# A pre-norm attention and ternary FFN layer: GpSimd taken out of the last two attention blocks, and the tail rearranged

## The chip, the cores and the metric

One core of a Trainium2 chip. The metric is the device time of one execution in microseconds. Engines as the profile names them: PE (TensorE, with PEld for its weight loads), DVE (VectorE), ACT (ScalarE), POOL (GpSimd), SP (the queue that issues DMAs).

## The reference

One transformer layer on x of 2048 tokens by 256, all in fp32:

```python
x = x + attn(layernorm(x), W_attn, W_out, b_out)     # 16 query heads of 16, 4 kv heads (v of 64), RoPE, softmax(q k / 4) v
x = x + ffn(layernorm(x), w1, w2, w3)

def _quantize(w):                                    # ternary weights
    gamma = jnp.mean(jnp.abs(w))
    return jnp.clip(jnp.round(w / (gamma + 1e-8)), -1.0, 1.0)
# ffn: hidden = sigmoid(x @ q(w1).T) * (x @ q(w2).T), 704 wide; hidden @ q(w3).T
```

## The kernel before, in words

Every engine has a program written out by hand; semaphores join them. Products that need more than 16-bit precision are split: a high part (16 bit) and the remainder, as two matmul passes.

**Attention** works in NB = 64 blocks (16 heads by 4 groups of 512 queries), each in STEPS = 8 steps of 256 keys; t = 8 b + s counts steps. In a step PE writes transposed scores of 256 keys by 512 queries to PSUM (`scores`, L1074), ACT takes the exponential to PF in fp32, 128 x 1024 (L565, `act_block`). The high part PHI is the upper half of each fp32 word, read in place; the remainder PF - PHI goes to PR in fp16, the first `share(t)` columns by GpSimd (L434, `pool_block`), the rest by DVE (L822, `low_part`). GpSimd waits for `r_dve` of the same step. In blocks 0 to 61 the share is 448 of 1024, in the last two 512 (`LASTW`). `product` (L1083) multiplies both parts with V: the first half of the columns waits for `r_pool` (`first_half`), the second for `r_dve` (`second_half`). PF and PR have four slots, so an exponential waits for the products four steps back (`pv_done`). At step s PE issues the scores of s + 2, then the products of s - 1; the last step's products of a block come at the head of the next block, and those of block 63 behind the loop. ACT takes the sums out of PSUM (`take_out`, L534), DVE joins and divides them (`collect` L752, L753; `normalise` L761).

Each block also prepares row maxima two blocks ahead (L541, L730, L741 to L747, L769, and a DMA of SP for each block). The last two blocks have none to prepare; DVE's `weights` does other work there: the means for the ternary scale (L791, L793), the largest W_out entry (L797, L858, L859, L803, L849 to L854, L806), and the low part of W_out (L810), while ACT converts its high part at step 1 of block 63 (L576), once L806 is done. In block 61 ACT sums the absolute FFN weights (L555).

**Bias.** Behind its last remainder GpSimd adds b_out to all 16 tiles of x in place (L445, counted by `bo_p`).

**Projection**, for 16 tiles of 128 tokens: PE transposes the context in fp32 (`turn`, L1203, eight transposes), ACT copies it to fp16 (`context_hi`, L601), DVE subtracts for the low part (`context_lo`, L774), PE projects with 24 matmuls (`project`, L1214). PE's order is turn 0, turn 1, then project(n), turn(n + 2). DVE adds the result to x (L927) and takes row statistics (L930, L931). Every fourth tile it finishes the second norm: variance (L657), the square root by ACT (L471), four small operations (L660 to L664), four normalised tiles (`normalised`, L668). PE transposes them (`second_turn`, L1226; behind turn(n + 2) for n = 4, 8, 12, and the last four tiles inside the FFN), ACT (L607) and DVE (`norm_low`, L915) split them into T2H and T2L. Between the tiles DVE makes the weights ternary: three passes for each of three matrices (`ternary`, L780, L782, L784), one pass behind each of the tiles 1, 2, 4, 5, 6, 8, 9, 10, 12.

**FFN**, for four groups of 512 tokens: 704 hidden columns are five chunks of 128 and one of 64 (`FCH`). For each chunk `up` (L1252) runs eight matmuls, two matrices by two halves of 256 rows by two parts; ACT takes the sigmoid (L635), DVE multiplies (L963), ACT makes the high part (`hidden_hi`, L624), DVE the low one (`hidden_lo`, L947). `down` (L1265) runs twelve matmuls for each of four token tiles, six chunks by two parts; the last chunk has 64 rows. It runs one group behind `up`. DVE adds to x (`results`, L954), SP stores. `up` of group 0's third chunk is followed by `second_turn(3)`. The gates and the results have PSUM slots: `up(i)` waits for the gate i - 3 (`hid_d`), a down tile for the result two before (`o_sb`).

Of the kernel before, what the change touches and what calls it, by code (L numbers as in the profile page):

```python
# [7 lines left out]
bf16 = mybir.dt.bfloat16  # L8
# [24 lines left out]
LASTW = 512  # L33
FCH = [(i * P, min(P, FF - i * P)) for i in range((FF + P - 1) // P)]
OC = NH * DV // P
# [3 lines left out]
PSLOTS = 6  # L39

# [3 lines left out]
def layer(nc, x, w_qkv, w_out, b_out, w1t, w2t, w3t, cos_t, sin_t, ksin_t, ident, out):  # L44
# [5 lines left out]
    with ctx:  # L50
# [3 lines left out]
        def sem(name):  # L54
# [21 lines left out]
        W1Q = WT[:, 0:DC * FF].rearrange("p (c n) -> p c n", c=DC)  # L76
        W2Q = WT[:, DC * FF:2 * DC * FF].rearrange("p (c n) -> p c n", c=DC)
# [58 lines left out]
            "wq_in", "k_tab_in", "q_tab_in", "id_in", "bo_in", "wo_in"))  # L136
        rw_in = [sem(f"rw_in{i}") for i in range(3)]
# [11 lines left out]
        (wabs, wsum, wgam, w_tern) = map(sem, ("wabs", "wsum", "wgam", "w_tern"))  # L149
# [30 lines left out]

        def kv_of(b):
# [63 lines left out]
        def _(sp):  # L245
# [124 lines left out]
        def _(pool):  # L370
# [4 lines left out]
            nc.gpsimd.memset(MP[:, :, :], 0.0).then_inc(cst_set, 1)  # L375
            pool.wait_ge(cst_set, 2)
# [62 lines left out]
            pool_block(NB - 2)  # L439

            pool_block(NB - 1)
# [6 lines left out]
        def _(act):  # L448
# [98 lines left out]

            w_abs = (W1Q, W2Q, W3Q)

            def sum_abs(m):  # L550
# [4 lines left out]
                nc.scalar.activation(w_abs[m].rearrange("p c n -> p (c n)").bitcast(bf16), (RW1, RW2, RW3)[m],  # L555
# [38 lines left out]
            take_out(NB - 1)  # L594
# [14 lines left out]

            for n in range(NT):  # L610
                context_hi(n)
                if n % 4 == 1 and n >= 4:
                    square_root(slice(n - 5, n - 1), std2_a)
                if n % 4 == 3 and n >= 4:
                    norm_high(n // 4 - 1)
            square_root(slice(NT - 4, NT), std2_a)

            def hidden_hi(i):
# [4 lines left out]
                rows = FCH[f][1]  # L623
                nc.scalar.copy(HP[0:rows, j % 2, 0, f, :], HD[0:rows, i % 4, :]).then_inc(hh_a, 1)  # L624

            NG = NC * len(FCH)
            for i in range(NG + 1):
                if i == 2:
                    norm_high(NC - 1)
                if i < NG:  # L630
                    rows = FCH[i % len(FCH)][1]
# [3 lines left out]
                    nc.scalar.activation(SG[0:rows, i % 2, :], PS[0:rows, 2 * (i % 3), :],  # L635
# [5 lines left out]
        def _(dve):  # L641
# [24 lines left out]
            def normalised(j, to, done):  # L666
                for n in range(4 * j, 4 * j + 4):
                    nc.vector.tensor_scalar(to[:, n, :], XS[:, n, :], MV[:, n, 0:1], RS[:, 5, n:n + 1],  # L668
                                            ALU.subtract, ALU.mult).then_inc(done, 1)
# [10 lines left out]
            def layer_norm(h):  # L680
# [5 lines left out]
                need(step(nc.vector.tensor_scalar(RS[:, 3, at], MV[:, at, 0], -1.0, None, ALU.mult)))  # L686
                nc.vector.tensor_tensor(RS[:, 6, at], RS[:, 3, at], RS[:, 5, at], ALU.mult).then_inc(rs_ready, 1)
# [89 lines left out]
            def ternary(i, k):  # L777
                raw, q = ((RW1, W1Q), (RW2, W2Q), (RW3, W3Q))[i]
                if k == 0:
                    need(step(nc.vector.tensor_scalar(raw, raw, WS[:, 12 + i:13 + i], -1.0, ALU.mult, ALU.max)))  # L780
                elif k == 1:
                    need(step(nc.vector.tensor_scalar(raw, raw, 1.0, 12582912.0, ALU.min, ALU.add)))  # L782
                else:
                    nc.vector.tensor_scalar(q.rearrange("p c n -> p (c n)"), raw, -12582912.0, None,  # L784
                                            ALU.add).then_inc(w_tern, 1)
# [539 lines left out]
```

## Time and profile before

| what | value |
|---|---|
| median of 3 runs | 1155.18 us (1154.84 to 1155.5) |
| the profiled execution | 1155.11 us |
| its span, first to last instruction | 1153.3 us |
| busy: PE, DVE, ACT, POOL | 96%, 89%, 78%, 46% |
| mean granted TensorE clock | 0.993 |

The profile is of one execution. Times in it count from the first instruction, in us unless marked ns. PE's matmuls overlap, so the sum of their durations says more than the pitch; the end of one contains its drain. A DVE or ACT instruction that follows another is shown starting a little before the other's end.

### The profile page before, as it was taken

Reading aid. Unit: us, or ns where it says so; the run is one execution under the profiler, and the core shown is the slowest. Engines: PE = TensorE matmul, PEld = TensorE weight load, DVE = VectorE, ACT = ScalarE, POOL = GpSimd, SP = SyncE. Lnnn points to the kernel's source line nnn. Section 1 sums busy time; section 2 is a strip of 40 time slices with the busy share of each in tenths; the row PEclk is TensorE's granted clock in tenths of the full one; section 3 lists DMA queues with packets and bytes.
Section 4 is the critical chain, followed back from the end, with each engine's and each line's share of the span. In section 5 each row is a group of like instructions: output and inputs, shape, how many; then the busy total and the mean of one; then the engine's idle time right before and its main releaser. Section 6 shows DMA issues by size and latency. Waiting matters only on the chain.

```text
span 1153.3 us, 29895 instructions
## 1 busy us (share of the span) xinstructions
PE 1103.2 (96%) x11322; PEld 785.9 (68%) x11322; DVE 1022.0 (89%) x2291; ACT 899.6 (78%) x1239; POOL 534.8 (46%) x566
## 2 busy tenths in 40 slices
PE   4869999999999999999999999999999999788998
PEld 2527777777777777777777777777777776577654
DVE  5778999999999999999999999999999998868764
ACT  5468888888888888888888888888888889532442
POOL 3645555555555555555555555555555554640000
PEclk9989999999999999999999999999999999999999
DMA  6341111223220000000000000000000000000001
GB/s 189 102 122 34 28 34 34 36 38 39 54 68 27 2 2 2 2 2 16 2 2 2 2 2 2 1 3 2 2 2 2 2 2 2 2 1 1 1 24 51
DMA packets 24052, 27.15 MB, mean 24 GB/s; under 512 B 6628, under 2 KB 21156, under 8 KB 23588
## 3 DMA queue, kind: packets, MB, share of 16 engines
q1 hardware_dynamic: 23908, 25.24, 9.3%
q8 instruction: 89, 1.46, 0.5%
q14 instruction: 55, 0.45, 0.1%
HBM read 18.22 MB, written 6.82 MB: 22 GB/s over the span
## 4 chain that ended last, share of the span: by engine, by line
PE 87%; DVE 5%; ACT 4%; issue 2%; POOL 1%; DMA 0%; DVEq 0%; ACTq 0%; POOLq 0%
PE PS L1083 39%; PE PS L1074 19%; PE PS L1060 10%; PE PS L1050 9%; PE PS L1252 4%; PE PS L1214 2%; PE PS L1265 2%; PE PS L1203 1%; DVE KA L774 1%; ACT PF L478 1%; DVE PR L822 1%; ACT PF L565 1%; PE PS L1023 0%; ACT AB L541 0%; DVE AB L730 0%
## 5 line engine op out<-in xcount | busy, mean ns | idle before, releaser
L434 POOL TENSOR_TENSOR PR<-PF 128x448 f16<-128x448 f32 (+1 forms) x512 | 482.4, 942 | 447.6 <-DVE PR L822 447.6
L1083 PE MATMUL PS<-VP,PF 128*128 128x129 f16 x4096 | 560.5, 220 | 5.4 <-POOL PR L434 5.1
L1083 PE MATMUL PS<-VP,PR 128*128 128x129 f16 x4096 | 557.8, 220 | 0.0
L565 ACT ACTIVATE PF<-PS 128x1024 f32<-128x1024 f32 x512 | 524.0, 1024 | 6.3 <-PE PS L1074 6.2
L822 DVE TENSOR_TENSOR PR<-PF 128x576 f16<-128x576 f32 (+1 forms) x512 | 450.2, 880 | 47.0 <-ACT PF L565 46.0
L1083 PEld LDWEIGHTS PS<-VP,PR 128*128 128x128 f16 x4096 | 400.4, 98 | 104.0 <-issue 0.3
L1083 PEld LDWEIGHTS PS<-VP,PF 128*128 128x128 bf16 x4096 | 400.4, 98 | 63.1 <-POOL PR L434 9.9
L541 ACT ACTIVATE AB<-PS 128x512 f32<-128x512 f32 x512 | 306.9, 600 | 99.4 <-DVE MX L730 73.2
L730 DVE CUSTOM_DVE_ANT_0 AB<-PS,AB 128x512 f32<-128x512 f32 x512 | 348.2, 681 | 14.0 <-PE PS L1060 5.9
L1074 PE MATMUL PS<-QC,KA 99*128 99x512 bf16 x1024 | 305.9, 379 | 4.8 <-ACT PF L565 3.9
L1050 PE MATMUL PS<-KB,QC 96*128 96x512 bf16 x256 | 98.8, 386 | 9.1 <-DMA KB<-uv_parts 3.9
L1060 PE MATMUL PS<-KB,QC 96*128 96x512 bf16 x256 | 99.4, 388 | 0.4 <-DVE MX L730 0.2
L1060 PE MATMUL PS<-XNT,QC 96*128 96x512 bf16 x256 | 98.2, 383 | 0.3
L1050 PE MATMUL PS<-XNT,QC 96*128 96x512 bf16 x256 | 97.2, 380 | 0.0
L1074 PEld LDWEIGHTS PS<-QC,KA 99*128 99x128 bf16 x1024 | 81.5, 98 | 22.2 <-ACT PF L565 5.6
L534 ACT COPY EV<-PS 128x516 f32<-128x516 f32 x64 | 37.8, 591 | 24.3 <-PE PS L1083 24.3
L1050 PEld LDWEIGHTS PS<-KB,QC 96*128 96x128 bf16 x256 | 24.6, 96 | 41.8 <-ACT AB L541 12.4
L1214 PE MATMUL PS<-WO,KA 128*128 128x256 f16 x384 | 44.6, 273 | 7.2 <-DVE KA L774 7.2
L601 ACT CAST KA<-PS 128x1024 f16<-128x1024 f32 x16 | 16.2, 1013 | 43.3 <-PE PS L1203 43.3
L761 DVE TENSOR_TENSOR QC<-CS,RR 128x256 f32<-128x256 f32 x64 | 48.7, 761 | 0.1
L752 DVE TENSOR_TENSOR CS<-EV 128x256 f32<-128x256 f32 x64 | 47.8, 747 | 0.0
L1214 PEld LDWEIGHTS PS<-WO,KA 128*128 128x128 f16 x384 | 37.0, 98 | 13.0 <-DVE KA L774 7.1
(122 smaller groups left out, 725.8 us busy)
## 6 DMA issues: line engine op xcount, KB each, us to landing
QC<-MPT SPq DMA_DIRECT2D x252, 0.8 KB
q_parts<-PT SPq DMA_DIRECT2D x8, 384.0 KB, 3.4
QC<-q_parts SPq DMA_DIRECT2D x24, 128.0 KB, 4.6
XS<-x_dram SPq DMA_DIRECT2D x4, 512.0 KB, 6.1
out_dram<-XS SPq DMA_DIRECT2D x16, 128.0 KB, 1.7
QC<-q_parts SPq DMA_DIRECT2D x48, 32.0 KB, 1.9
QC<-q_parts SPq DMA_DIRECT2D x24, 64.0 KB, 2.8
KA<-k_parts SPq DMA_DIRECT2D x6, 192.0 KB, 4.0
```

What stands on the lines that cost most here:

```text
L434: nc.gpsimd.tensor_tensor(PR[:, s % 4, 0:width], PF[:, s % 4, 0:width], PHI[:, s % 4, 0:width], ALU.subtract).then_inc(r_pool, 1)
L541: nc.scalar.activation(AB[:, g % 2, :], PS[:, x_bank(g), :], ACT.Abs).then_inc(abs_a, 1)
L565: nc.scalar.activation(PF[:, s % 4, :].rearrange("p (k n) -> p k n", k=2), SCO[:, 2 * (s % 2):2 * (s % 2) + 2, :], ACT.Exp).then_inc(e_don ...
L730: nc.vector.tensor_tensor_reduce(AB[:, g % 2, :], PS[:, x_bank(g) + 1, :], AB[:, g % 2, :], 0.5, -3.0e38, ALU.add, ALU.max, MX[:, b % 2, p ...
L752: nc.vector.tensor_tensor(CS[:, :, :], EV[:, :, 0:DV], EV[:, :, DV + 1:ACCW], ALU.add).then_inc(cs_d, 1)
L761: nc.vector.tensor_tensor(QX[:, h // 2, j, h % 2, :, :, :], CS[:, :, :].rearrange("p (r i) e -> p r i e", r=2), rr, ALU.mult).then_inc(nor ...
L822: nc.vector.tensor_tensor(PR[:, slot, first:], PF[:, slot, first:], PHI[:, slot, first:], ALU.subtract).then_inc(r_dve, 1)
L1050: nc.tensor.matmul(PS[:, x_bank(g), :], QC[0:KROWS, b, p // 2 * P:(p // 2 + 1) * P], halves(kv_of(b))[0:KROWS, 2 * (p % 2), :], start=True ...
L1060: nc.tensor.matmul(PS[:, x_bank(g) + 1, :], QC[0:KROWS, b, p // 2 * P:(p // 2 + 1) * P], halves(kv_of(b))[0:KROWS, 2 * (p % 2) + 1, :], st ...
L1074: last = nc.tensor.matmul(SCO[:, 2 * (s % 2) + k, :], KA[0:QROWS, k0:k0 + P], QC[0:QROWS, b, :], start=True, stop=True)
L1083: last = nc.tensor.matmul(ACC[:, i, :], p[:, s % 4, col:col + P], VP[:, 2 * s + k, kv_of(b), 0:ACCW], start=(s == 0 and k == 0 and i % 2 = ...
L1214: last = nc.tensor.matmul(PS[:, 4 + n % 2, 0:D], CT[:, n % 4, w, c, :], WO[:, v, c, :], start=(c == 0 and k == 0), stop=(c == OC - 1 and k ...
```

## The change

- `share(t)` is 0 in blocks 62 and 63: DVE makes all 1024 columns, `first_half` waits for `r_dve` there, and GpSimd runs `pool_block` for blocks 0 to 61 only. The bias additions follow directly.
- On PE `turn(0)` stands ahead of the last products of block 63; on ACT `take_out(63)` stands behind `context_hi(0)`.
- Ternary weights: scaling and rounding (adding 1.5 x 2^23) in one ACT pass for each matrix, `rounded`, behind tiles 0, 1, 2; one DVE pass that clips the rounded numbers, `clip`, behind tiles 2, 3, 4; one ACT pass that takes the constant away, `ternary`, behind tiles 4, 5, 6. Two one-column memsets at the start hold the constants.
- The second norm: DVE makes bias and scale for each row (`offsets`, two small operations), ACT applies them (`second_norm`, four activations of 128 x 256).
- The last 64 columns of w1 and w2 stand side by side as one tile of 128 (w2's columns are rolled by 64 on the host, the sixth chunk of W12 is 64 of each). One group of four matmuls gives the sigmoid's input in partitions 0 to 63 and the factor in 64 to 127. High and low parts of the hidden chunk lie in the two halves of one tile, and w3's last 64 rows are loaded twice (a second DMA on SP behind `wabs`), so `down` has eleven matmuls of 128 rows.

```diff
         def share(t):
-            return POOLW[(t + 1) % 2 if t else 1] if t < STEPS * (NB - 2) else LASTW
+            return POOLW[(t + 1) % 2 if t else 1] if t < STEPS * (NB - 2) else 0
...
+            sp.wait_ge(wabs, 3)
+            sp.dma_start(RW3[HALF:P, (FF // P) * D:], w3t[(FF // P) * P:, :]).then_inc(rw_dup, 16)
...
             for b in range(NB - 2):
                 pool_block(b)
-            pool_block(NB - 2)
-
-            pool_block(NB - 1)
...
+            def rounded(i):
+                raw = (RW1, RW2, RW3)[i]
+                if i == 0:
+                    act.wait_ge(magic_set, 2)
+                    act.wait_ge(wgam, 1)
+                if i == 2:
+                    act.wait_ge(rw_dup, 16)
+                nc.scalar.activation(raw, raw, ACT.Identity, bias=WS[:, 6:7], scale=WS[:, 12 + i:13 + i]).then_inc(tern_a, 1)
+            def ternary(i):
+                act.wait_ge(tern_d, i + 1)
+                q = (W1Q, W2Q, W3Q)[i]
+                nc.scalar.activation(q, (RW1, RW2, RW3)[i].rearrange("p (c n) -> p c n", c=q.shape[1]), ACT.Identity,
+                                     bias=WS[:, 7:8]).then_inc(w_tern, 1)
+            def second_norm(j):
+                act.wait_ge(rs_ready, 2 + j + 1)
+                for n in range(4 * j, 4 * j + 4):
+                    nc.scalar.activation(X2[:, n, :], XS[:, n, :], ACT.Identity, bias=RS[:, 6, n:n + 1],
+                                         scale=RS[:, 5, n:n + 1]).then_inc(x2_ready, 1)
             for n in range(NT):
                 context_hi(n)
+                if n == 0:
+                    take_out(NB - 1)
                 if n % 4 == 1 and n >= 4:
                     square_root(slice(n - 5, n - 1), std2_a)
+                    second_norm(n // 4 - 1)
                 if n % 4 == 3 and n >= 4:
                     norm_high(n // 4 - 1)
+                if n < 3:
+                    rounded(n)
+                if 4 <= n < 7:
+                    ternary(n - 4)
             square_root(slice(NT - 4, NT), std2_a)
+            second_norm(NC - 1)
...
+            def clip(i):
+                raw = (RW1, RW2, RW3)[i]
+                dve.wait_ge(tern_a, i + 1)
+                nc.vector.tensor_scalar(raw, raw, MAGIC - 1.0, MAGIC + 1.0, ALU.max, ALU.min).then_inc(tern_d, 1)
...
                     rstd(slice(n - 3, n + 1), std2_a, 3 + n // 4, n // 4 + 1)
-                    normalised(n // 4, X2, x2_ready)
+                    offsets(slice(n - 3, n + 1))
                 if n % 4 == 1 and n >= 5:
                     norm_low(n // 4 - 1)
-                if n in TERNARY:
-                    ternary(*TERNARY[n])
+                if 2 <= n < 5:
+                    clip(n - 2)
...
-                nc.vector.tensor_tensor(HD[0:rows, i % 4, :], SG[0:rows, i % 2, :], PS[0:rows, 2 * (i % 3) + 1, :],
+                gate = PS[hidden(f), 2 * (i % 3) + (0 if f == LASTF else 1), :]
+                nc.vector.tensor_tensor(HD[hidden(f), i % 4, :], SG[hidden(f), i % 2, :], gate,
                                         ALU.mult).then_inc(hid_d, 1)
...
             def first_half(b, s):
-                pe.wait_ge(r_pool, STEPS * b + s + 1)
+                if share(STEPS * b + s):
+                    pe.wait_ge(r_pool, STEPS * b + s + 1)
+                else:
+                    pe.wait_ge(r_dve, STEPS * b + s + 1)
                 product(b, s, 0)
...
             pe.wait_ge(e_done, 8 * NB)
             turn(0)
+            first_half(NB - 1, STEPS - 1)
+            second_half(NB - 1, STEPS - 1)
             turn(1)
...
-                for w, wq in enumerate((W1Q, W2Q)):
+                for w in range(1 if f == LASTF else 2):
+                    at = h0 if w == 0 else FF + HALF + h0
...
-                    for f, (_, rows) in enumerate(FCH):
-                        for k in range(2):
+                    for f in range(len(FCH)):
+                        for k in range(1 if f == LASTF else 2):
```

## Rows read from the trace of the kernel before

**Rows 1.** Windows: width; busy of PE, PEld, DVE, ACT, POOL; granted clock, DMA share, GB/s.

```profile
979.00:1012.50 33.50, 25.24 (x312) 19.10 (x310) 26.80 (x45) 17.91 (x19) 21.26 (x19) 0.98 0.01 2
1030.00:1082.00 52.00, 45.66 (x402) 39.96 (x401) 41.77 (x90) 15.79 (x21) 0.00 (x0) 1.00 0.00 1
1082.00:1151.00 69.00, 67.63 (x394) 35.51 (x391) 41.64 (x79) 29.12 (x52) 0.00 (x0) 1.00 0.08 29
```

**Rows 2.** Chain of work that ended last, from 985 us: start, us, what.

```profile
993.92 1.10 PE PS L1083 x16
...
1010.79 1.75 PE PS L1083 x16
...
1016.77 2.78 PE PS L1214 x24
1020.42 2.62 PE PS L1214 x24
...
1110.15 10.58 PE PS L1252 x48
1120.74 6.08 PE PS L1265 x48
```

**Rows 3.** Timeline of DVE in blocks 62 and 63: start, us, what, idle before.

```profile
978.43 0.92 DVE L822 TENSOR_TENSOR PR<-PF 128x512 f16<-128x512 f32 x1
...
984.97 1.12 DVE L822 TENSOR_TENSOR PR<-PF 128x512 f16<-128x512 f32 x1
...
993.20 0.15 DVE L849 TENSOR_SCALAR WC<-WC 128x1 uint32<-128x1 uint32 x1
...
993.96 0.92 DVE L806 TENSOR_TENSOR YS<-WC,SC 128x1 f32<-128x1 f32 x1
...
1008.94 0.68 DVE L822 TENSOR_TENSOR PR<-PF 128x512 f16<-128x512 f32 x1
```

**Rows 4.** Timeline of POOL around the end of the blocks.

```profile
984.49 1.04 POOL L434 TENSOR_TENSOR PR<-PF 128x512 f16<-128x512 f32 x1 [0.70 <-DVE PR L822]
...
1010.70 11.34 POOL L445 TENSOR_TENSOR XS<-XS,BO 128x256 f32<-128x256 f32 x16
```

**Rows 5.** Groups by line and form, 975 us to the end: busy, mean ns, idle before.

```profile
L822 DVE TENSOR_TENSOR PR<-PF 128x512 f16<-128x512 f32 x16 | 15.1, 953 | 3.5 <-ACT PF L565 3.4
```

**Rows 6.** Timeline of ACT: first norm, W_out conversion, the FFN's first sigmoids.

```profile
10.35 4.06 ACT L478 ACTIVATE PF<-XS,RS 128x256 f32<-128x256 f32 x8 [1.57 <-DVE RS L687]
...
995.52 2.01 ACT L576 ACTIVATE WO<-XNT,WC 128x2048 f16<-128x2048 f32 x1
...
1083.81 1.28 ACT L635 ACT_TABLE_LOAD   x1
1085.10 1.13 ACT L635 ACTIVATE QC<-PS 128x512 f32<-128x512 f32 x2
```

**Rows 7.** Timeline of PE: a turn, and the fourth up tile.

```profile
1029.87 1.04 PE L1203 MATMUL PS<-ID,QC 128*128 128x128 f32 x8
...
1088.03 0.38 PE L1252 MATMUL PS<-PR,WT 128*128 128x512 f16 x1
```

**Rows 8.** Timeline of DVE in the projection stage and the FFN.

```profile
1043.60 0.94 DVE L780 TENSOR_SCALAR PT<-PT,WS 128x1408 f32<-128x1408 f32 x1
...
1051.79 1.38 DVE L668 TENSOR_SCALAR PF<-XS,MV,RS 128x256 f32<-128x256 f32 x4
1053.08 1.22 DVE L774 TENSOR_TENSOR KA<-PS,KA 128x1024 f16<-128x1024 f32 x1
...
1090.81 0.68 DVE L963 TENSOR_TENSOR QC<-QC,PS 128x512 f32<-128x512 f32 x1
```

**Rows 9.** Timeline of PEld in a down group.

```profile
1105.20 0.11 PEld L1265 LDWEIGHTS PS<-WT,QC 64*128 64x128 f16 x2 [0.21 <-issue]
```

**Rows 10.** Windows of four us ahead of the projections, as rows 1.

```profile
1004.00:1008.00 4.00, 2.66 (x36) 1.82 (x33) 4.00 (x4) 1.03 (x1) 3.37 (x3) 1.00 0.02 4
1008.00:1012.00 4.00, 2.29 (x29) 2.12 (x30) 1.62 (x2) 0.00 (x0) 3.04 (x4) 0.88 0.00 0
```

More of the change, by code:

```diff
@@ L178, in layer, with hidden @@
         block = ctx.enter_context(nc.Block())
+        def hidden(f):
+            return slice(HALF, P) if f == LASTF else slice(0, P)
         def kv_of(b):
@@ L622, in hidden_hi @@
                     act.wait_ge(o_ready, 4 * (j - 1))
-                rows = FCH[f][1]
-                nc.scalar.copy(HP[0:rows, j % 2, 0, f, :], HD[0:rows, i % 4, :]).then_inc(hh_a, 1)
+                nc.scalar.copy(HP[hidden(f), j % 2, 0, f, :], HD[hidden(f), i % 4, :]).then_inc(hh_a, 1)
             NG = NC * len(FCH)
@@ L630, in _ @@
                 if i < NG:
-                    rows = FCH[i % len(FCH)][1]
+                    f = i % len(FCH)
                     act.wait_ge(g_ready, i + 1)
@@ L634, in _ @@
                         act.wait_ge(hid_d, i - 1)
-                    nc.scalar.activation(SG[0:rows, i % 2, :], PS[0:rows, 2 * (i % 3), :],
+                    nc.scalar.activation(SG[hidden(f), i % 2, :], PS[0:FCH[f][1], 2 * (i % 3), :],
                                          ACT.Sigmoid).then_inc(sig_a, 1)
@@ L664, in rstd, with offsets @@
                 need(step(nc.vector.tensor_tensor(r[5], r[2], r[3], ALU.mult)))
[L666 to L669, printed above, removed]
+            def offsets(at):
+                need(step(nc.vector.tensor_scalar(RS[:, 3, at], MV[:, at, 0], -1.0, None, ALU.mult)))
+                nc.vector.tensor_tensor(RS[:, 6, at], RS[:, 3, at], RS[:, 5, at], ALU.mult).then_inc(rs_ready, 1)
             def statistics(j):
@@ L685, in layer_norm @@
                 rstd(at, std_a, h + 1, h + 1)
-                need(step(nc.vector.tensor_scalar(RS[:, 3, at], MV[:, at, 0], -1.0, None, ALU.mult)))
-                nc.vector.tensor_tensor(RS[:, 6, at], RS[:, 3, at], RS[:, 5, at], ALU.mult).then_inc(rs_ready, 1)
+                offsets(at)
             def rope(i):
@@ L920, in _ @@
             normalise(NB - 1)
-            TERNARY = dict(zip((1, 2, 4, 5, 6, 8, 9, 10, 12), itertools.product(range(3), range(3))))
             for n in range(NT):
@@ L944, in hidden_lo @@
                 j, f = divmod(i, len(FCH))
-                rows = FCH[f][1]
                 dve.wait_ge(hh_a, i + 1)
-                nc.vector.tensor_tensor(HP[0:rows, j % 2, 1, f, :], HD[0:rows, i % 4, :], HP[0:rows, j % 2, 0, f, :],
+                low = HP[0:HALF, j % 2, 0, f, :] if f == LASTF else HP[:, j % 2, 1, f, :]
+                nc.vector.tensor_tensor(low, HD[hidden(f), i % 4, :], HP[hidden(f), j % 2, 0, f, :],
                                         ALU.subtract).then_inc(hl_d, 1)
@@ L958, in _ @@
                     norm_low(NC - 1)
-                rows = FCH[i % len(FCH)][1]
+                f = i % len(FCH)
                 dve.wait_ge(sig_a, i + 1)
@@ L1244, in up @@
                 j, f = divmod(i, len(FCH))
-                h0, rows = FCH[f]
+                h0 = FCH[f][0]
                 tok = slice(j * 512, (j + 1) * 512)
@@ L1262, in down @@
                         pe.wait_ge(o_sb, n - 1)
-                    for f, (_, rows) in enumerate(FCH):
-                        for k in range(2):
-                            last = nc.tensor.matmul(PS[:, 6 + n % 2, 0:D], HP[0:rows, j % 2, k, f, i * P:(i + 1) * P],
-                                                    W3Q[0:rows, f, :], start=(f == 0 and k == 0),
-                                                    stop=(f == len(FCH) - 1 and k == 1))
+                    for f in range(len(FCH)):
+                        for k in range(1 if f == LASTF else 2):
+                            last = nc.tensor.matmul(PS[:, 6 + n % 2, 0:D], HP[:, j % 2, k, f, i * P:(i + 1) * P],
+                                                    W3Q[:, f, :], start=(f == 0 and k == 0), stop=f == LASTF)
                     last.then_inc(o_ready, 1)
```

34 lines of the change are left out of this document (14 added, 20 removed).

## The prediction

> **What bounds it now.** I read the windows first, then the chain, then one engine at a time. The 62 head blocks ahead of 979 us are not touched, apart from two one-column memsets at the start. Behind them lie three stages [rows 1]. In the last two blocks (979 to 1012.5) TensorE works 25.2 of 33.5 us, VectorE 26.8 and GpSimd 21.3: they wait for each other. In the projection stage (1030 to 1082) TensorE has 45.7 of 52 us and VectorE 41.8. In the FFN (1082 to 1151) TensorE has 67.6 of 69 us, so matmul time taken out there comes off the end. The chain agrees: it runs through the FFN's matmuls in blocks of 10.58 us (48 up matmuls) and 6.08 us (48 down matmuls) [rows 2].
>
> **Part A: the last two blocks.** The sixteen remainders (L822) become 1024 columns wide on VectorE, and the sixteen of GpSimd (L434) go. The chain of these blocks is VectorE's own queue, from the first narrow remainder at 978.43 to the end of the last at 1009.62, 31.2 us [rows 3]. What is in it:
> - Waits for GpSimd. The remainder at 984.97 took 1.12 us where the undisturbed last one took 0.68, because the GpSimd operation that began at 984.49 ran until 985.53 [rows 3, 4]. The sixteen sum to 15.1 us [rows 5], so 15.1 - 16 x 0.68 = 4.2 us are waiting. Four more two-input operations (L747, L806, L810, L761) lose some 0.8 each: L806 takes 0.92 for one column. That is 3.1; together 7.3 us.
> - The wider work. The only 1024-column VectorE subtraction is L774 with 1.22 us [rows 8]; 1.22 - 0.68 = 0.54, sixteen times 8.6 us.
> - Idle time for ScalarE, 3.5 us [rows 5]. It is the W_out conversion L576 (2.01 us) in front of an exponential of 1.02. VectorE's wider remainder covers half a microsecond more of it, and smaller waits vanish: 1.8 stay.
>
> Without GpSimd: 31.2 - 7.3 + 8.6 - 1.7 = 30.8 us. But GpSimd is not silent. Its program goes straight from block 61 to the sixteen bias additions L445, which now start near 979 instead of 1010.70 and need 11.34 us [rows 4]. Each has SBUF inputs, as L434 has, so each should hold up a two-input VectorE operation. VectorE has 6.2 us in block 62 that needn't wait (two L730 on PSUM, 0.68 each, two L797 of 1024 columns, at 1.2 as L774, some fifteen operations of a few columns, at 0.15 to 0.2 each, as the one at 993.20 [rows 3]). The rest, 11.3 - 6.2 = 5.1 us, I take as added. Bounds: 0 (nothing collides, or all of it falls in gaps) and 11.3. So the last remainder ends at 978.4 + 30.8 + 5.1 = 1014.3, 4.7 us later than before.
>
> The way from there to the first projection shrinks. Before, GpSimd's last L434 (1.04), sixteen products at half clock (1.75), two turns, the copy and the subtraction followed each other until 1016.77, 7.15 us [rows 2 to 4]. Now turn 0 and its copy lie ahead; left are sixteen products, 0.9 at full clock (the 1.10 of the row less the last one's drain [rows 2]), turn 1 with 0.9 (1.04 with its drain [rows 7]), and 0.1 of handing over: 1.9 us, which covers the subtraction of 1.22. First projection at 1016.2: **part A gains 0.6 us**. The clock may go either way. It was granted at 1.00 (2.4 GHz) in 1004 to 1008, with TensorE busy 2.66 of 4 us, and 0.88 on average in the next 4, with 2.29 busy [rows 10]. Turn 0 now stands in the last gap, so I take full clock; at the lower level products and turn cost 1.8 us more.
>
> **Part B: projection stage.** Nine ternary passes of VectorE become three clips; six passes go to ScalarE, which has 16 of 52 us of work [rows 1]. Where do the passes lie on the path? Between project(5) and project(7), and project(9) and project(11), one pass stands ahead of the context subtraction that releases the next projection, 0.94 us [rows 8]. The clips come at n = 2 to 4. So 0.94 and 1.0 (the wider third matrix) are gained; the other passes lay in VectorE time that TensorE did not wait for.
>
> Against it: the second norm. Before, four VectorE operations in 1.38 us [rows 8], whose transposes overlapped them, and the subtraction of 1.22 set the next projection. Now two more four-column operations (0.4), four ScalarE activations (the nearest rows: eight in 4.06 us, 0.51 each [rows 6], so 2.0) and 0.6 for the last transposes: 3.0 against 2.6, plus semaphores, 0.5 us later at each of project(5), (9) and (13). The table load of 1.28 ahead of its square root stays as it is there. Sum: 0.94 + 1.0 - 1.5, **part B gains 0.5 us**. The rounding (at most 2.0 us each, by the 2048-column L576) and the last ternary passes run on ScalarE while TensorE is 3.5 us per tile: nothing, unless they come between a turn and its copy.
>
> **Part C: the FFN.** The last 64 columns cost eight matmuls per 512 tokens, four for each of two matrices; joined they cost four. 48 matmuls in 10.58 us are 0.22 each, so four times four save 3.5 us. The down group drops from 12 to 11 matmuls. There is more: the weight loads of a down tile show ten of 128 rows, a gap of 0.21, then two of 64 rows [rows 9], and another gap as large before the next tile. A tile takes 6.08 / 4 = 1.52 us where twelve at 0.109 (24 of L1214 in 2.62 [rows 2]) would take 1.31. With one shape the switch should go: 11 x 0.109 = 1.20, so 16 x 0.32 = 5.1 us. The up tiles lose the same kind of switch, 0.24 in 10.58 us, four times 0.9. Together 9.5 us; 5.2 if the switch stays.
>
> Given back, first: the sigmoid's table load (1.28 us, at 1083.81) now stands behind the second norm of the last four tiles. It waits for 1.5 us of row statistics and 2.1 of activations: 3.6 us later. The first gate was ready 1.6 us before TensorE needed it (sigmoid from 1085.10, two in 1.13 us, so 0.6 for one; 0.68 for the gate; together 1086.4 against 1088.03 [rows 6 to 8]); 2.0 us show. In this trace the load takes 1283 ns and the sigmoid starts 1.29 us after it began. The Trainium skill (ScalarE: Activation LUTs, What ACT_TABLE_LOAD costs) gives 2.66 us for a switch, as it adds a drain; by that the stage would lose 1.4 us more and the total be 1148.9, but no drain shows in the row [rows 6]. Second: with an up tile of 0.9 us ahead of the down tiles, VectorE's gate and remainder (0.68 each) for two tiles come ahead of the first result it adds, so the third down tile waits 0.3 us for its bank, three times: 0.9. **Part C gains 9.5 - 2.0 - 0.9 = 6.6 us.** The second load of w3's last rows (64 KB, on SP's queue behind the last row maxima, near 990) has landed 10 us before ScalarE asks; the queue's next transfers are the outputs. It costs nothing.
>
> **Sum.** 0.6 + 0.5 + 6.6 = 7.7 us against the profiled execution of 1155.11 (span 1153.3), which is the median of the runs (1155.18) but for 0.07: 1147.4. A measurement of this kernel tells some 0.2% (2.3 us) from no change.
>
> **Rivals.**
> - *No collision.* The additions cost VectorE nothing: for it speaks that GpSimd can run them in VectorE's waits for exponentials; against, every row where both have SBUF inputs. 1147.4 - 5.1 = 1142.3. Chance 0.14.
> - *The switch stays.* The gap belongs to the bank change and not to the shape. Against it: it also lies inside a tile, after ten loads, where nothing changes bank. 1147.4 + 4.3 = 1151.7. Chance 0.10.
> - *Full blocking.* All of the 11.3 us fall on VectorE: 1147.4 + 6.2 = 1153.6, within 0.2%. It needs VectorE never to get in ahead of a waiting addition and nothing to be hidden; the rows show one waiting engine getting the next turn. The Trainium skill (SBUF, State Buffer: Who interferes with whom) has whichever engine starts first keep the port for its whole instruction while the other blocks; taken strictly, with every addition first, that is this rival. Chance 0.08.
> - *Slower: the clock.* VectorE paces blocks 62 and 63, TensorE has gaps in each step, and the clock drops to 1.2 GHz early instead of at 1011. The products and scores are 21 us at full clock, 43 at half, against VectorE's 36: 7 us more, and with the last products, turns and first two projections still at half some 5 more: 1159. It decides once the clock is low over more than about 20 us; 10 us lost turn the gain into a loss of over 0.2%. Against: the stretch that was 67% busy kept 1.00 [rows 10], and block 62 will be busier. Chance 0.04.
> - *The change is not what it says*: GpSimd isn't out of the last two blocks, as the additions are there. That is in the forecast. Other, smaller shifts: 0.06, within 0.2% or better.
>
> **Numbers.** Forecast 1147.4, chance 0.58, with 1145 to 1150 for it. The range reaches down to the first rival and up to the second, 1141.5 to 1151.7; left out are full blocking, the clock and mishaps. Faster by over 0.2%: 0.89; within: 0.07; slower: 0.04.
>
> **What the profile after would show.** Right: L445 in 979 to 1001, L822 of 1024 columns at 1.2 us alone and near 1.9 where an addition ran; first projection at 1016; a down tile of 1.20 us without gaps; sigmoid 0 some 6.7 us after the last projection, and a TensorE gap of 2 us before the fourth up tile. Wrong: L822 never over 1.3 us; down tiles of 1.4 us; a granted clock under 1 in blocks 62 and 63; context copies on ScalarE that wait behind a ternary pass.

## The result and the profile after

| | before | after |
|---|---|---|
| median of 5 runs | 1154.84 us | 1148.0 us (1147.13 to 1148.52) |
| profiled execution, span | 1155.11, 1153.3 us | 1147.13, 1145.3 us |
| busy: PE, DVE, ACT, POOL | 96, 89, 78, 46% | 96, 89, 80, 46% |
| mean granted TensorE clock | 0.993 | 0.990 |

The ratio is 0.9945 (95% interval 0.9934 to 0.9956), 5.1 to 7.6 us less. To see where it went I cut each trace at four marks that both kernels have: ACT's take-out of block 0 and of block 61 (both from unchanged code), the first projection, the first up tile.

| us | before | after | gained |
|---|---|---|---|
| start to take-out 0 (the prelude) | 101.38 | 99.39 | 1.99 |
| to take-out 61 | 878.86 | 878.75 | 0.11 |
| to the first projection (part A) | 36.53 | 33.69 | 2.84 |
| to the first up tile (part B) | 65.21 | 66.56 | -1.35 |
| to the end (part C) | 71.32 | 66.91 | 4.41 |

The first row is not the edit: over all traces below it lies between 99.1 and 102.7. The blocks behind it take the same 14.35 us each, but for one of 14.6 to 14.7 and the last before the mark, 17.4, in both kernels. The last row goes by spans given to 0.1 us. What the edit did in the profiled execution is 2.84 - 1.35 + 4.41 = 5.9 us, inside the interval.

The three stages of [rows 1] in the kernel after (windows of the same place in the work; columns as there):

```profile
976.90:1010.40 33.50, 26.48 (x310) 20.83 (x308) 31.12 (x45) 19.00 (x20) 20.29 (x16) 0.90 0.01 4
1028.00:1080.00 52.00, 46.90 (x383) 39.38 (x381) 34.78 (x79) 22.59 (x35) 0.00 (x0) 0.97 0.00 1
1080.00:1145.00 65.00, 57.63 (x354) 33.98 (x352) 40.33 (x73) 32.12 (x56) 0.00 (x0) 1.00 0.10 33
```

The clock column has changed: 0.90 and 0.97 where before it read 0.98 and 1.00. Two of the three stages have it. The prediction had named a granted clock under 1 in blocks 62 and 63 as a sign of being wrong.

**Last two blocks.** POOL's timeline, then the wide remainders of DVE by form (busy, mean ns, idle before; answers to [rows 4, 5]):

```profile
976.66 20.53 POOL L455 TENSOR_TENSOR XS<-XS,BO 128x256 f32<-128x256 f32 x16
```
```profile
L857 DVE TENSOR_TENSOR PR<-PF 128x1024 f16<-128x1024 f32 x16 | 21.4, 1355 | 1.6 <-ACT PF L575 1.6
```

Both sides of a collision pay: sixteen additions need 20.5 us instead of 11.34, a remainder 1.36 us on average where it takes 1.2 alone. They do not pay at the same time. DVE's timeline, the third remainder and the seventh:

```profile
980.06 1.22 DVE L857 TENSOR_TENSOR PR<-PF 128x1024 f16<-128x1024 f32 x1
...
989.96 1.76 DVE L857 TENSOR_TENSOR PR<-PF 128x1024 f16<-128x1024 f32 x1
```

The first five additions (976.66 to 985.3) took 1.71 to 1.79 us each, and the second to fifth remainders beside them 1.18 to 1.22, as without them. Only the sixth to the ninth remainder took 1.66 to 1.76. And PE's timeline at the same time:

```profile
987.76 0.60 PE L1109 MATMUL PS<-QC,KA 99*128 99x512 bf16 x2 [1.87 <-DMA QC<-MPT]
990.09 0.80 PE L1184 MATMUL PS<-DG,ONES 128*128 128x128 f32 x2 [1.73 <-DVE DG L894]
```

TensorE stands still for 1.87 us for the row maxima of block 63 and for 1.73 us for the largest W_out entry, with two matmuls between; the windows say what follows:

```profile
986.00:990.00 4.00, 0.60 (x2) 0.13 (x2) 3.93 (x7) 1.02 (x1) 4.00 (x6) 0.78 0.05 17
990.00:994.00 4.00, 3.91 (x27) 3.30 (x28) 4.00 (x4) 0.49 (x1) 4.00 (x4) 0.50 0.01 4
```

TensorE worked 0.60 of 4 us (the kernel before 2.78 in the window 986 to 990 of its own trace), and in the next 4 the granted clock was 0.50, 1.2 GHz: it is now busy all the time and slow.

**Projection stage.** PE around projection 5:

```profile
1030.78 0.33 PE L1260 MATMUL PS<-ID,PF 128*128 128x128 f32 x1 [1.23 <-ACT PF L640]
1031.27 0.33 PE L1260 MATMUL PS<-ID,PF 128*128 128x128 f32 x1 [0.16 <-ACT PF L640]
...
1033.11 4.20 PE L1248 MATMUL PS<-WO,KA 128*128 128x256 f16 x24
```

The 24 matmuls take 4.20 us instead of 2.78 [rows 2]; in 1034 to 1036 the granted clock was 0.50. Ahead of them the norm's transposes wait for one ScalarE activation each.

**FFN.** ACT and PE at its head (answers to [rows 6, 7]), then PEld and PE in the down groups (to [rows 9]):

```profile
1081.71 2.08 ACT L640 ACTIVATE PF<-XS,RS 128x256 f32<-128x256 f32 x4 [1.51 <-DVE RS L709]
1083.80 1.28 ACT L675 ACT_TABLE_LOAD   x1
1085.10 1.08 ACT L675 ACTIVATE QC<-PS 128x512 f32<-128x512 f32 x2
```
```profile
1086.47 0.39 PE L1289 MATMUL PS<-PR,WT 128*128 128x512 f16 x1 [1.86 <-DVE QC L998]
...
1115.55 2.56 PE L1302 MATMUL PS<-WT,QC 128*128 128x256 f16 x22
1118.76 2.47 PE L1302 MATMUL PS<-WT,QC 128*128 128x256 f16 x21 [0.65 <-DVE XS L988]
```
```profile
1100.21 2.50 PEld L1302 LDWEIGHTS PS<-WT,QC 128*128 128x128 f16 x22
1103.63 1.43 PEld L1302 LDWEIGHTS PS<-WT,QC 128*128 128x128 f16 x14 [0.93 <-DVE XS L988]
```

The table load stands behind the second norm, and TensorE waits 1.86 us for the first gate before its fourth up tile. Two down tiles now run as one piece of 22 loads with no gap for a change of shape, and before the third stands a wait for its bank.

### The profile page after: what moved, and what is told of

Read it like the earlier page. It is cut to its first block, busy times and chain, and to the rows that moved or that the text cites. A ratio compares the mean times of both kernels' runs of the same rounds, so it can differ in the third digit from the quotient of the medians.

```text
span 1145.3 us, 29821 instructions
## 1 busy us (share of the span) xinstructions
PE 1095.7 (96%) x11290; PEld 785.9 (69%) x11290; DVE 1017.9 (89%) x2277; ACT 915.6 (80%) x1261; POOL 524.5 (46%) x552
## 3 DMA queue, kind: packets, MB, share of 16 engines
q8 instruction: 89, 1.46, 0.5%
## 4 chain that ended last, share of the span: by engine, by line
PE 85%; DVE 6%; ACT 5%; issue 3%; DMA 1%; POOL 1%; SPq 0%; DVEq 0%; ACTq 0%; POOLq 0%
PE PS L1118 39%; PE PS L1109 19%; PE PS L1095 10%; PE PS L1085 9%; PE PS L1289 3%; PE PS L1248 2%; PE PS L1302 1%; DVE PR L857 1%; PE PS L1237 1%; ACT PF L488 1%; ACT PF L575 1%; ACT PF L640 1%; DVE AB L769 1%; PE PS L1058 0%; DVE QC L981 0%
## 5 line engine op out<-in xcount | busy, mean ns | idle before, releaser
L447 POOL TENSOR_TENSOR PR<-PF 128x448 f16<-128x448 f32 x496 | 462.8, 933 | 434.9 <-DVE PR L857 434.9
L857 DVE TENSOR_TENSOR PR<-PF 128x576 f16<-128x576 f32 (+1 forms) x512 | 456.4, 892 | 44.9 <-ACT PF L575 44.0
L1085 PEld LDWEIGHTS PS<-XNT,QC 96*128 96x128 bf16 x256 | 24.7, 96 | 29.0 <-ACT AB L551 6.2
```

Source lines behind the costliest of these rows:

```text
L447: nc.gpsimd.tensor_tensor(PR[:, s % 4, 0:width], PF[:, s % 4, 0:width], PHI[:, s % 4, 0:width], ALU.subtract).then_inc(r_pool, 1)
L857: nc.vector.tensor_tensor(PR[:, slot, first:], PF[:, slot, first:], PHI[:, slot, first:], ALU.subtract).then_inc(r_dve, 1)
L1085: nc.tensor.matmul(PS[:, x_bank(g), :], QC[0:KROWS, b, p // 2 * P:(p // 2 + 1) * P], halves(kv_of(b))[0:KROWS, 2 * (p % 2), :], start=True ...
```

## Experiments

All variants of the kernel after, but for the third. The columns are the stages of the table above, from one trace of each. The diffs are excerpts, with `...` where lines are left out.

| run | A | B | C | span | median us | ratio, 95% |
|---|---|---|---|---|---|---|
| after | 33.69 | 66.56 | 66.91 | 1145.3 | 1148.0 | 0.9945 [0.9934, 0.9956] |
| 1 additions late | 32.82 | 64.90 | 66.8 | 1143.7 | 1144.55 | 0.9932 [0.9918, 0.9946] |
| 2 norm on DVE | 34.19 | 63.96 | 64.74 | 1144.4 | 1146.15 | 0.9936 [0.9921, 0.9951] |
| 3 before + joined tiles | 35.04 | 65.20 | 64.74 | 1144.6 | 1147.35 | 0.9949 [0.9934, 0.9965] |
| 4 third bank | 33.67 | 66.57 | 64.4 | 1143.8 | 1145.82 | 0.9941 [0.9925, 0.9956] |
| 5 maxima moved, additions late | 30.55 | 66.56 | 66.83 | 1142.3 | 1145.18 | 0.9923 [0.991, 0.9935] |
| 6 maxima moved | 34.25 | 66.46 | 66.8 | 1146.4 | 1149.22 | 0.9958 [0.9944, 0.9972] |
| 7 turn 0 last | 36.43 | 66.48 | 66.9 | 1147.6 | 1149.4 | 0.9962 [0.9948, 0.9976] |
| 8 ternary on DVE | 33.69 | 68.52 | 66.9 | 1147.0 | 1149.19 | 0.9968 [0.9954, 0.9981] |
| 9 table ahead | 33.69 | 63.49 | 66.9 | 1143.6 | 1145.59 | 0.9936 [0.9918, 0.9955] |
| 10 all, additions in the loop | 30.71 | 62.63 | 61.15 | 1137.0 | 1138.78 | 0.9874 [0.9859, 0.9888] |
| 11 all, additions late | 30.56 | 62.62 | 61.16 | 1134.7 | 1136.14 | 0.9848 [0.9831, 0.9865] |

The medians move by 2 to 3 us with the prelude as well, so a step of 1 or 2 us is read from its stage and not from the median. Where the code of a stage is that of the kernel after, the stage repeats: A 33.67 to 33.69 in after and runs 4, 8 and 9, B 66.46 to 66.57 in after and runs 4 to 7. The two exceptions, A of run 2 and B of run 1, are those in which the clock fell at other places, or not at all.

**1. Additions late.**

```diff
             pool.wait_ge(bo_in, 16)
+            pool.wait_ge(r_dve, STEPS * NB)
             for n in range(NT):
```

> The changed kernel, with the sixteen bias additions of GpSimd held until VectorE's last remainder is done. Theory (the additions collide with VectorE's two-input operations in block 62): the way from the first to the last 1024-column remainder is 30.8 us (33.6 in the changed kernel), the additions take 11.3 us in all instead of 20.5, and the kernel takes 2.8 us less, 1145.2 against 1148.0. Rival (they lie in VectorE's idle time, which is only shown differently): still 33 us or more, no change of the total.

POOL did them in 11.39 us from 1010.27. DVE's tenth remainder ended 3.4 us earlier (18.64 us behind the start of the first instead of 22.01), but A fell by 0.87 only, not by the 2.8 expected. The row by form and a window say where the rest went:

```profile
L858 DVE TENSOR_TENSOR PR<-PF 128x1024 f16<-128x1024 f32 x16 | 19.4, 1227 | 4.1 <-ACT PF L576 4.1
```
```profile
990.00:994.00 4.00, 3.98 (x28) 3.37 (x29) 3.96 (x6) 0.76 (x2) 0.00 (x0) 0.50 0.02 4
```

2.0 us less busy, but 2.5 more idle: the exponential waits for TensorE, which stopped (1.83 and 0.88 us) and whose clock fell to 0.50 here too. B fell by 1.66, in code that is the same: the clock at projection 5 stayed at 1.00 in this trace. Projection 5 came 6.97 us behind projection 4 instead of 7.22, and projection 6 3.49 behind it instead of 4.91. So 1.66 us is the price of the low clock in B, and 6.97 the distance without it.

**2. Second norm on VectorE**: four `tensor_scalar` in place of `offsets` and `second_norm`.

```diff
-                    second_norm(n // 4 - 1)
...
-            second_norm(NC - 1)
...
-                    offsets(slice(n - 3, n + 1))
+                    for m in range(n - 3, n + 1):
+                        nc.vector.tensor_scalar(X2[:, m, :], XS[:, m, :], MV[:, m, 0:1], RS[:, 5, m:m + 1],
+                                                ALU.subtract, ALU.mult).then_inc(x2_ready, 1)
```

> The changed kernel, with the second norm back on VectorE (four operations for each four tiles, no bias row). Theory (ScalarE's activations lengthen the chain in front of the projections 5, 9, 13 and of the first sigmoid, and the gaps they open between four transposes let TensorE's clock fall): 0.56 us less at each of projections 9 and 13, 0.8 at 5, projection 5 back at 2.63 us instead of 4.03 (1.4 less), the fourth up tile 2.0 us earlier: 5.3 less in all, 1142.7. Rival 1 (the clock falls for another reason, the wait for the square root's table): 3.9 less, and 4.03 us stays. Rival 2 (VectorE's added 1.4 us for each four tiles takes it back): 0 to 1 less.

B fell by 2.6 and C by 2.17. Of B, 1.66 is the clock, which stayed at 1.00 (as in run 1), and 0.56 each lies ahead of projections 9 and 13 (5.00 us between projections instead of 5.56). Projection 5 itself did not come back: it stood 7.21 us behind projection 4, against 6.41 before and 6.97 in run 1. DVE's timeline shows what stands there now:

```profile
1033.51 1.38 DVE L968 TENSOR_SCALAR PF<-XS,MV,RS 128x256 f32<-128x256 f32 x4
1034.81 0.88 DVE L818 TENSOR_SCALAR PT<-PT 128x1408 f32<-128x1408 f32 x1
1035.62 1.21 DVE L811 TENSOR_TENSOR KA<-PS,KA 128x1024 f16<-128x1024 f32 x1
```

The second clip comes behind tile 3, where before no ternary pass stood, ahead of the subtraction that releases the projection.

A, whose code is that of the kernel after, was 0.5 us longer. Two windows of blocks 62 and 63:

```profile
994.00:996.50 2.50, 2.50 (x19) 2.04 (x18) 2.50 (x3) 0.00 (x0) 2.50 (x3) 0.50 0.02 7
1004.00:1007.00 3.00, 3.00 (x25) 2.45 (x23) 3.00 (x4) 1.53 (x3) 0.00 (x0) 0.50 0.00 0
```

The clock was low for 3.4 us in block 62 where in the kernel after it was low for 6.8, and the way from the first to the last remainder was the same 33.62 us. It fell again at 1003.8; turn 0 then began at 1012.14, behind the start of the last remainder (1012.10) instead of 0.47 us ahead of it, and that is the half microsecond.

**3. Joined tiles alone, in the kernel before**: only the layout of W12, the second load of w3's rows, and `up`, `down`, the gate and the hidden split with them.

```diff
...
-                    for f, (_, rows) in enumerate(FCH):
-                        for k in range(2):
+                    for f in range(len(FCH)):
+                        for k in range(1 if f == LASTF else 2):
```

> The kernel before, with the joined last tiles of the FFN alone (and w3's last rows loaded twice). Theory: a down tile takes 1.20 us, the weight-load gaps of 0.21 are gone, up loses 1.1 us for each group: 9.4 less, and the third down tile of each of three groups waits 0.8 us for its bank: 2.5 back; 6.9 less than before, 1147.9. Rival 1 (the gaps stay with uniform tiles): 2.7 less, 1152.1. Rival 2 (the bank wait was made by the late start of the first sigmoids): 9.4 less, 1145.4.

C fell by 6.58 against before. Its first group has `1102.94 2.58 PE L1278 ... x22 [0.65 <-DVE XS L965]`: the bank wait belongs to the joined tiles themselves. And A took 35.04 with the code of before, since there was no clock loss at 1011 to 1016: 1.5 us of before's 36.53 are that loss.

**4. A third bank for the down tiles** (bank 5, free in the FFN but for the third chunk's gate).

```diff
+                if j >= 2 and f == 2:
+                    pe.wait_ge(o_sb, 4 * (j - 1))
...
-                    if n >= 2:
-                        pe.wait_ge(o_sb, n - 1)
+                    if n >= 3:
+                        pe.wait_ge(o_sb, n - 2)
...
-                            last = nc.tensor.matmul(PS[:, 6 + n % 2, 0:D], HP[:, j % 2, k, f, i * P:(i + 1) * P],
+                            last = nc.tensor.matmul(PS[:, (6, 7, 5)[n % 3], 0:D], HP[:, j % 2, k, f, i * P:(i + 1) * P],
```

> The changed kernel, with a third PSUM bank (5, free while down runs) in turn for the down tiles. Theory (the third down tile waits for the sum of the first, which stands behind the gates and remainders of two chunks): the wait of 0.65 to 0.8 us in three groups goes, 2.0 to 2.5 less, 1145.8. Rival (VectorE is late by as much and the next wait takes it): under 0.7 less.

C fell by 2.5: 44 down matmuls in one piece of 4.97 us. That is the price of the bank wait, some 0.83 in each of three groups.

**5 and 6. Work moved in block 62.** The maxima of block 63 are turned one step earlier and the W_out broadcast stands behind the products of its step instead of ahead of them; run 5 also delays the additions as run 1 does, run 6 doesn't.

```diff
-                    if s == 3 and ahead >= 1:
+                    if ahead >= 1 and s == (2 if ahead == 1 else 3):
                         turn_max(b + 1)
...
+                    tile(b, s, 0)
+                    first_half(b, s - 1)
+                    tile(b, s, 1)
+                    second_half(b, s - 1)
                     if s == 6 and ahead == 1:
                         pe.wait_ge(wo_amax, 1)
...
-                    tile(b, s, 0)
-                    first_half(b, s - 1)
-                    tile(b, s, 1)
-                    second_half(b, s - 1)
```

> The changed kernel, with the bias additions late (as e1) and two moves in block 62: on TensorE the small product that spreads the W_out maximum stands behind the products of its step instead of ahead of them, and on VectorE the transpose of block 63's row maxima stands one remainder earlier. Theory (TensorE idles there for over 3 us with 0.6 us of work between, its clock falls to 1.2 GHz for some 6 us, and the late products hold the copy of the sums, the W_out conversion and the exponentials): granted clock 1.00 throughout 988 to 998, VectorE's idle time before remainder 506 falls from 4.1 to 1.8 us, the first to the last 1024-column remainder takes 30.5 us (32.75 in e1), 2.2 less in all. Rival (VectorE's own order sets the end, the clock does not matter): 32.5 us or more.

> The changed kernel with the two moves of e5 and the additions left where the change put them. Theory (collision and clock loss hide each other: VectorE is 3.4 us late by the additions, TensorE as late by its clock): the clock stays at 1.00 or falls for less long, but the first to the last remainder takes 33 us or more, under 0.7 us less than the changed kernel. Rival (the clock loss alone sets the end): 31.4 us.

Windows of run 5, at the place of the two windows of after:

```profile
986.00:990.00 4.00, 2.35 (x22) 1.45 (x22) 3.92 (x7) 1.08 (x2) 0.00 (x0) 1.00 0.10 16
990.00:994.00 4.00, 3.40 (x43) 2.43 (x42) 3.86 (x10) 1.62 (x2) 0.00 (x0) 1.00 0.02 4
```

The clock stays up there, and the way from first to last remainder takes 30.49 us. Windows of run 6:

```profile
990.00:994.00 4.00, 2.28 (x28) 1.57 (x25) 3.93 (x6) 1.02 (x1) 4.00 (x5) 1.00 0.00 0
996.00:999.00 3.00, 3.00 (x19) 1.88 (x17) 2.86 (x9) 1.31 (x2) 1.80 (x2) 0.50 0.00 0
```

Here the clock is up until the ninth remainder, the last that meets an addition, has begun, and low from 995.9 to 999.3. The ninth remainder ends 20.16 us behind the start of the first, against 16.46 in run 5: 3.7 late. The last one is 3.7 late too (34.20 against 30.49). So the collision alone costs 3.7 us, and this low clock adds nothing behind it. Run 1 has the other half: stops and low clock without a collision cost 2.27 (32.76). In after, with both, it is 3.14 (33.63): they hide each other. Run 6 came out 0.6 longer than after and not shorter, since its fourth and fifth remainders meet additions as well (1.46 and 1.35 us, in after 1.21 and 1.18).

**7. Turn 0 behind the last products**, the take-out of block 63 before its copy.

```diff
-                context_hi(n)
                 if n == 0:
                     take_out(NB - 1)
+                context_hi(n)
...
-            turn(0)
             first_half(NB - 1, STEPS - 1)
             second_half(NB - 1, STEPS - 1)
+            turn(0)
             turn(1)
```

> The changed kernel with turn 0 and its copy behind the last products and the take-out of block 63, as before. Theory: the way from the start of the last remainder to the first projection (3.1 us in the changed kernel) becomes 1.2 for the remainder + 0.9 products + 0.9 turn + 1.0 copy + 1.2 subtraction + 0.2 = 5.4, 2.3 us more; with the clock at its lower level behind the last gap 1 us more still. Rival (something else is late): under 1 us more.

A rose by 2.7: from the start of the last remainder to the first projection 5.83 us, against 3.09.

```profile
1010.66 1.92 PE L1237 MATMUL PS<-ID,QC 128*128 128x128 f32 x16
1014.23 2.78 PE L1248 MATMUL PS<-WO,KA 128*128 128x256 f16 x24 [1.65 <-DVE KA L813]
```

**8. Ternary passes back on VectorE**, nine in their places of before.

```diff
-                if n < 3:
-                    rounded(n)
-                if 4 <= n < 7:
-                    ternary(n - 4)
...
-                if 2 <= n < 5:
-                    clip(n - 2)
+                if n in TERNARY:
+                    ternary(*TERNARY[n])
```

> The changed kernel with the nine ternary passes on VectorE as before. Theory: projection(7) and (11) start 0.9 to 1.0 us later, counted from projection(5) and (9) (9.1 us with the slow clock, 7.7 without), and nothing else moves: 1.9 us more in all. Rival (the passes lie in free time of VectorE): no change; rival 2 (in the first group, VectorE no longer has the clip there, but a pass of ScalarE was in the way): projection(5) 0.5 us earlier.

B rose by 1.96: projections 7 and 11 come 5.20 and 5.27 us behind 6 and 10 where after has 4.21 twice. No clip stands ahead of projection 5 here, and still it came 7.12 us behind projection 4 and projection 6 another 5.01, together 12.13 as in after (7.22 + 4.91). So in the kernel after the clip costs next to nothing beside ScalarE's norm (0.1 us at projection 5, nothing at 6); run 2 shows that it costs 0.8 once the norm is back on VectorE.

**9. Square root table loaded ahead**, by a one-column Sqrt behind context copy 3.

```diff
+                if n == 3:
+                    nc.scalar.activation(WS[:, 15:16], SC[:, 5:6], ACT.Sqrt, scale=0.0)
```

> The changed kernel with one more square root, of a scratch column, behind the fourth context copy, so that its table is loaded ahead of the first second norm. Theory (the load of 1.28 us lies on the chain in front of projection 5): projection 5 starts 1.3 us earlier, 5.9 instead of 7.2 us behind projection 4, the gaps are shorter and the clock may stay up (1.4 more). Rival (VectorE's clip of w2 and the subtraction of 1.22 set projection 5 once the load is gone): 0.5 us earlier.

B fell by 3.07. The clock stayed at 1.00, which is worth 1.66 (run 1). The other 1.41 are the table load: projection 5 came 5.56 us behind projection 4, against 6.97 in run 1, where the clock was up as well. TensorE's own column before that tile (windows of PE alone: time, busy, clock, DMA; after and then this run):

```profile
1028.00:1032.00 4.00, 2.44 (x18) 1.00 0.00 0
1032.00:1034.00 2.00, 1.84 (x11) 0.65 0.00 0
1034.00:1036.00 2.00, 2.00 (x11) 0.50 0.00 0
```
```profile
1028.00:1032.00 4.00, 3.67 (x30) 1.00 0.00 0
1032.00:1034.00 2.00, 1.84 (x17) 1.00 0.00 0
1034.00:1036.00 2.00, 2.00 (x21) 1.00 0.03 8
```

**10 and 11. All repairs together**: norm on VectorE, third bank, moved maxima, table ahead, the last hidden low part ahead of the results; the additions one per block in blocks 8 to 23 (run 10) or behind the last remainder (run 11).

```diff
+                    n = b - 8
+                    if s == 2 and 0 <= n < NT:
...
+                        nc.gpsimd.tensor_tensor(XS[:, n, :], XS[:, n, :], BO[:, :], ALU.add).then_inc(bo_p, 1)
```

> All that helped, together: norm on VectorE (e2), a bias addition in each of blocks 8 to 23, behind step 1 of GpSimd, instead of the sixteen in block 62, the moves of e5, the third bank (e4), the last chunk's remainder ahead of the results of group 2 (1.1 us), and the square root's table early (e9). Theory (the stages are in a row, so the gains add): take-out of block 61 to the first projection 30.6 us as in e5 (33.7 in the changed kernel), projections to the first up tile 62.8 (66.6; e2 had 64.0), from there to the end 61.2 (66.9; e2 had 64.7), 12.6 less than the changed kernel, about 1135. Rival (GpSimd's additions delay the remainders of blocks 8 to 23, which TensorE waits for): the blocks from 8 to 23 take over 14.36 us each, and the gain shrinks by that.

> The stages kept from the run with all five repairs (second norm on VectorE, third down bank, last-columns order, square root table ahead, row maxima moved into blocks 62), but the bias additions stand behind the last remainder instead of beside blocks 8 to 23. Theory (in the loop each addition costs VectorE 0.16 us, 2.7 us in all, and behind the last remainder they run beside the projections for next to nothing): from the take-out of block 0 to that of block 61 878.8 us again instead of 881.5; from there to the first projection 30.6; first projection to first up tile 62.6 to 63; from there to the end 61.2; a span 2.7 us shorter than 1137.0 for the same start, a median near 1136. Rival (late additions hold up the additions of x and the context subtractions in the first three projections, as in the kernel before, by 1 us or more): first projection to first up tile 63.6 or more, and the median 1137 or above.

A and B add up as their single runs said. C is 5.75 below after, where runs 2 and 4 give 2.17 and 2.5; the other 1.1 would be the move of the last low part, which no run has alone. In the loop the additions made blocks 1 to 61 take 881.53 us, 2.7 more: each block with one took 14.51 us instead of 14.35. Behind the last remainder (11.38 us from 1009.19) they cost nothing that shows, B 62.62 against 62.63. The clock fell in block 62 in run 10 although the stops are filled there, and not in run 11, which has the same code in that stage:

```profile
993.50:996.50 3.00, 3.00 (x19) 2.34 (x20) 3.00 (x4) 1.03 (x1) 0.00 (x0) 0.50 0.02 5
```

It cost 0.15 us of A. The median of run 11 is 18.2 us below that of the kernel before beside it (1154.37), and 12 below after.

## Why the prediction was right, and where it was not

The total was 0.6 us off, and that is luck. Its terms were 0.6, 0.5 and 6.6 and came out as 2.84, -1.35 and 4.41: A gained 2.2 more than forecast, B and C 4.0 less together, and the prelude happened to be 2.0 shorter in the profiled execution. Of the signs that the prediction named, the additions in block 62 with long remainders beside them, the down tiles without gaps and the wait before the fourth up tile came; so did one of its signs of being wrong, the granted clock under 1 in block 62.

- **Collision, 5.1 us.** Right in kind, too large. The forecast had 30.8 + 5.1 = 35.9 us from first to last remainder; it took 33.63, and this 2.3 is the miss of part A. The 30.8 is the 30.49 of run 5. The collision is 3.7 in run 6 against run 5, and 3.1 in the kernel after. The sum took all but 6.2 us of the additions as delay of VectorE; but the first five delayed no remainder, it was they that took 1.7 us and more. What the sum did not have is that TensorE stops near 988 and falls to half clock. That costs 2.27 where VectorE is not late (run 1 against run 5, stops and clock together), and nothing that shows in the kernel after: without the collision only 0.87 comes back, and with half as long a low clock (run 2) the way is the same 33.62. The Trainium skill (SBUF — State Buffer, Who interferes with whom) calls the shared port an exclusive lock. In this case VectorE lost 3.4 us to 20.5 us of additions and GpSimd 9.2 to VectorE: each waits for the other's instruction and neither keeps the other out. The rival of full blocking is refuted by that, and the rival of no collision by run 1 and run 6.
- **The way to the first projection** was to take 1.9 us from the end of the last remainder; it is 3.09 less 1.22, 1.87. Turn 0 ahead is worth 2.7 (run 7). This term was right, but the comparison with before flattered the change: before lost 1.5 us to its own low clock there, and the forecast took the row as it was (1.75 us for sixteen products). Against a trace without that loss (run 3) part A gains 1.35.
- **Ternary passes, 0.94 + 1.0.** Right: 1.96 by run 8. The clips were costed at nothing, and in the kernel after that holds (run 8). It would not have held with the norm on VectorE: the clip behind tile 3 then stands between the norm and the releasing subtraction, 0.8 us (run 2).
- **Second norm, 0.5 us three times.** Right in size: 0.56 at projections 9 and 13, and 0.56 at 5 where the clock stayed up (6.97 in run 1 against 6.41 before). Missed: ahead of projection 5 TensorE stands still for 1.23 us, the transposes trickle at 0.49 us each, and the clock falls, 1.66 us. That is nearly all of the miss of part B. The forecast left the table load ahead of this square root as it stood; loaded early it gives back 1.41, and the clock loss with it (run 9). Each activation has two pointer operands and goes at 0.52 us (2.08 for four). The Trainium skill (ScalarE: Activation LUTs, What ACT_TABLE_LOAD costs) gives 186 ns + 0.833 ns for each element and 93 ns for each such operand, less 93 of overlap; an estimate from these is 0.49 us for 256 elements, close to the 0.52 of the trace.
- **FFN, 9.5 us of matmuls and switch.** 6.58 (run 3) and the 2.5 that its bank wait eats (run 4) make 9.1. Right, the switch of weight shape included: the rival that it stays is out.
- **Head of the FFN, 2.0 us.** Right: 2.03 by the time from first up tile to fourth (8.08 against 6.05), 2.17 by run 2. The table load took 1.28 us and the sigmoid began 0.02 us behind it. By an estimate from the 2.66 us that the Trainium skill (ScalarE: Activation LUTs, What ACT_TABLE_LOAD costs) gives for a switch, 1.4 more would have shown (a total of 1148.8, for which the prediction has 1148.9); no drain does.
- **Bank wait, 0.9 us.** Wrong in size: 2.5, and this is the miss of part C with the 0.4 of the row above. The forecast allowed 0.3 for each third tile; the wait is 0.65 on PE, 0.93 on PEld, and 0.83 came back for each in run 4. The two gates and low parts stand ahead of the result in full, since two tiles of 1.28 us (2.56 for 22 matmuls) no longer cover them.
- **The clock as a rival** was given 0.04 for 20 us or more at the low level, and did not come in that size: 6.8 us in block 62 and 3.4 at projection 5. Its mechanism did occur. It is the miss of B, and not that of A. The mistake was to treat the clock as one rare case instead of a term in each place where the change makes TensorE wait.

Open: why the same code kept its clock at one time and not at another. Seven traces have ScalarE's norm behind the table load ahead of projection 5; in six (after, runs 4 to 8) the clock fell there, in run 1 it did not. In the six traces without one or the other (before, runs 2, 3, 9, 10, 11) it never did. So the loss goes with the two together, but no run controls when it comes, and with one trace of each it cannot be told how often the 1.66 us are paid.

## What to carry to other kernels

Where work is moved between engines, look first for the places in which TensorE then stands still, and price them twice: the wait itself, and the matmuls behind it at 1.2 GHz. The second price counts only where TensorE is what the others wait for next: 1.66 us at projection 5, nothing that shows in block 62, where VectorE was as late. Moving an operation off a busy engine gains only where it stood ahead of a release; ask also which operation now stands there (the second clip) and whether a one-time cost, such as a table load, can be put where nobody waits. A faster inner tile shortens the cover of the engine that frees its buffer: the joined tiles needed a third bank to give all that they had.

## What the runs showed of the hardware

- A change from weight loads of 128 rows to 64 rows and back costs some 0.1 us each way on PEld (a gap of 0.21 us where the pitch is 0.11 [rows 9]); without it 22 loads run in 2.50 us. It is the shape and not the bank, as the bank changes within those 22.
- A GpSimd addition and a VectorE operation that meet both get longer (11.34 to 20.53 us for sixteen additions; 1.23 to 1.36 us for a remainder on average, 1.76 at most). Beside a remainder of 1.2 us an addition can take 1.7 us or more and the remainder lose nothing, as the first five did. In blocks 8 to 23 a 256-column addition made the block 0.16 us longer (run 10).
- Two stops of TensorE of 1.87 and 1.73 us with 0.6 us of work between were followed by 1.2 GHz. The same stage with stops of 0.89 and 0.56 us kept 2.4 GHz in runs 5 and 11, but not in run 10, where 3.4 us at 1.2 GHz cost 0.15 (A 30.71 against 30.56).
